# Two of four contexts loaded already transposed, with mean and root of the layer norm sent through DRAM onto all partitions

## What was changed

The host also gives contexts 2 and 3 transposed, features on partitions, and the kernel loads them in that form (one load of 384 KB each) over the tiles of two row copies that are no longer needed. The row copies are still loaded, for the statistics. GpSimd writes the root over the variance in `mv`; SyncE stores mean and root (128 x 6 numbers) to DRAM and loads them back broadcast onto all 128 partitions. VectorE subtracts the mean and multiplies by the root over the turned copy, 128x768, where before it made three operations of 128x256 on rows. ScalarE applies weight and bias from SBUF instead of PSUM. Contexts 0 and 1 are as before.

```diff
@@ -69,6 +69,8 @@
 FINAL = PAIRS_OF[-1][-LAST_PAIRS:]
 SUMMED_OF = PAIRS_OF[:-1] + [PAIRS_OF[-1][:-LAST_PAIRS]]
 NORM_AT = {0: 1, 2: 2, 4: 3}
+RAW = (2, 3)
+RAW_LOADED_AT, ROWS_STORED_AT, ROWS_LOADED_AT = 14, {2: 22, 3: 9}, {2: 24, 3: 10}
 RECIPROCAL_WITHIN = (1, 3, 5)
 ROWS_NORMED_AT = {3: 0, 6: 1, 7: 2}
 VECTOR_ROOTS = (0, 1)
@@ -119,7 +121,12 @@
 def turns(t):
-    return [t // 2 + 1] if t % 2 == 0 and t // 2 + 1 < E else []
+    return [t // 2 + 1] if t % 2 == 0 and t // 2 + 1 < E and t // 2 + 1 not in RAW else []
+
+
+def raw_turns(t):
+
+    return [t // 2 + 1] if t % 2 == 0 and t // 2 + 1 in RAW else []
 def rows_of(t):
@@ -307,6 +314,7 @@
 def program(nc, io, out):
     ff_copy = nc.dram_tensor("ff_copy", [P, FF_COLS], F32, kind="Internal").ap()
+    ctx_rows = nc.dram_tensor("ctx_rows", [len(RAW), SP_ * SC * 2], F32, kind="Internal").ap()
     with ExitStack() as ctx:
         arena = ctx.enter_context(nc.sbuf_tensor("arena", [P, 53000], F32))
         base = nc.sbuf_base - 53000 * 4
@@ -350,7 +358,11 @@
         ctxT_lo = [sb("ctxT_lo%d" % n, [P, KC, SKP], F32R) for n in range(2)]
         k_at = place["next"]
         keys = sb("keys", [P, PAIRS, SKP])
+        raw_at = place["next"]
         ctx_in += [sb("ctx_in%d" % n, [SP_, SC, DIM]) for n in (1, 2)]
+        raws_of_ctx, end = over(raw_at, *[("ctx_raw%d" % e, [P, KC, SKP], F32) for e in RAW])
+        ctx_raw = dict(zip(RAW, raws_of_ctx))
+        assert end <= place["next"]
         sums = sb("sums", [SP_, SUMS, 2, NQ])
         (folded_lo,), _ = over(place["next"], ("folded_lo", [P, GROUP, NQ], F32R))
         (blocks,), _ = over(place["next"], ("blocks", [P, P], F32))
@@ -378,6 +390,8 @@
         x1_n = sb("x1_n", [NQ, E, DIM])
         (xT,), end = over(x1_at, ("xT", [P, KC, E, P], F32))
         assert end <= place["next"]
+        (rows_of_ctx,), end = over(x1_at + 4 * DIM, ("rows_of_ctx", [P, SP_ * SC * 2], F32))
+        assert end <= place["next"]
         ident = sb("ident", [P, P])
         smalls = sb("smalls", [P, SMALLS])
         lnc_w, lnc_b, lnl_w, lnl_b, s1, s2, t1, t2, s3 = (smalls[:, SMALL_FIRST[n]:SMALL_FIRST[n] + SMALL_COLS[n]] for n in SMALL_COLS)
@@ -452,6 +466,9 @@
         x_normed, x_biased = sem("x_normed"), sem("x_biased")
         newton, column_newton, vector_newton = sem("newton"), sem("column_newton"), sem("vector_newton")
         ctx0_rstd, exp_loaded = sem("ctx0_rstd"), sem("exp_loaded")
+        raw_in = {e: sem("raw_in%d" % e) for e in RAW}
+        rows_stored, rows_in = sem("rows_stored"), sem("rows_in")
+        raw_centred, raw_normed, raw_shifted, raw_cut = (sem(n) for n in ("raw_centred", "raw_normed", "raw_shifted", "raw_cut"))
         unit_ready, act_emptied, dve_emptied = sem("unit_ready"), sem("act_emptied"), sem("dve_emptied")
         head_done, x_head, x_split = sem("head_done"), sem("x_head"), sem("x_split")
         scores_ready, exp_done, clipped = sem("scores_ready"), sem("exp_done"), sem("clipped")
@@ -529,8 +546,32 @@
                         sp.wait_ge(ctx_normed, SC * (e + 1 - len(ctx_in)))
                     sp.dma_start(ctx_in[e % len(ctx_in)][:], io["ctx"][e - 1]).then_inc(ctx_loaded[e], 16)
+                def load_raw(e):
+
+                    if e == RAW[0]:
+                        sp.wait_ge(ctx_normed, 2 * SC)
+                    else:
+                        sp.wait_ge(stats_done, 3 * SC)
+                    sp.dma_start(ctx_raw[e][:], io["ctx_turned"][RAW.index(e)]).then_inc(raw_in[e], 16)
+
+                def store_rows(e):
+
+                    sp.wait_ge(rstd_ready, e)
+                    sp.dma_start(ctx_rows[RAW.index(e)].rearrange("(p n) -> p n", p=SP_), mv[0:SP_].rearrange("p c k -> p (c k)")
+                                 ).then_inc(rows_stored, 16)
+
+                def load_rows(e):
+
+                    n = RAW.index(e)
+                    sp.wait_ge(rows_stored, 16 * (n + 1))
+                    sp.dma_start(rows_of_ctx[:], ctx_rows[n:n + 1].broadcast_to([P, SP_ * SC * 2])).then_inc(rows_in, 16)
+
                 def copy_ff(first, end):
                     for n in range(first // COPY, end // COPY):
+                        if n == RAW_LOADED_AT:
+                            load_raw(RAW[0])
+                        if n == ROWS_STORED_AT[RAW[0]]:
+                            store_rows(RAW[0])
                         lane = n % COPY_LANES
                         if n >= COPY_LANES:
@@ -545,6 +586,10 @@
                 def load_early():
                     for n in range(EARLY // LOAD):
+                        if n == ROWS_STORED_AT[RAW[1]]:
+                            store_rows(RAW[1])
+                        if n == ROWS_LOADED_AT[RAW[1]]:
+                            load_rows(RAW[1])
                         lane = n % LOAD_LANES
                         if n >= LOAD_LANES:
@@ -578,12 +623,14 @@
                 load_ctx(2)
                 load_ctx(3)
                 copy_ff(0, EARLY)
+                load_rows(RAW[0])
                 for n in KV_COLS:
                     sp.wait_ge(tails[n], 1)
                 sp.wait_ge(wo_cut, 2)
                 wait_ready(sp, ("Q", PAIRS - 1))
                 wait_copied(EARLY)
+                load_raw(RAW[1])
                 load_early()
                 copy_ff(EARLY, FF_COLS)
@@ -605,12 +652,12 @@
                 def roots(out, mean_var, n, ready, at_least, done):
                     pool.wait_ge(ready, at_least)
-                    inverse_root(nc, pool, out[:], mean_var[:, :, 1:2], [const[:, 0:n, k:k + 1] for k in range(3)],
+                    inverse_root(nc, pool, out, mean_var[:, :, 1:2], [const[:, 0:n, k:k + 1] for k in range(3)],
                                  [work[:, 0:n, k:k + 1] for k in range(3)], newton, NEWTON_OPS * roots_done["n"], done)
                     roots_done["n"] += 1
                 def ctx_roots(e):
-                    roots(rstd, mv, SC, mv_ready, SC * (e + 1), rstd_ready)
+                    roots(mv[:, :, 1:2], mv, SC, mv_ready, SC * (e + 1), rstd_ready)
                 nc.gpsimd.memset(ident[:], 0.0).then_inc(ident_set, 1)
                 pool.wait_ge(ident_set, 1)
@@ -689,8 +736,9 @@
                     spaces = [open_unit(("K", e, m)) for m in pairs]
                     for k in range(KC):
-                        if 0 in pairs:
-
+                        if 0 in pairs and e in RAW:
+                            pe.wait_ge(raw_cut, KC * RAW.index(e) + k + 1)
+                        elif 0 in pairs:
                             wait_emptied(pe, ("X", e, k), "D")
                         for m, ps in zip(pairs, spaces):
                             w = slice(m * P, (m + 1) * P)
@@ -1037,6 +1085,12 @@
                         nc.scalar.activation(ctx_f[:, k, :], bank(("X", e, k))[:, 0:SKP], ACT.Identity,
                                              scale=lnc_w[:, k:k + 1], bias=lnc_b[:, k:k + 1]).then_inc(act_emptied, 1)
+                def shift_raw(e):
+                    act.wait_ge(raw_normed, RAW.index(e) + 1)
+                    for k in range(KC):
+                        nc.scalar.activation(ctx_f[:, k, :], ctx_raw[e][:, k, :], ACT.Identity,
+                                             scale=lnc_w[:, k:k + 1], bias=lnc_b[:, k:k + 1]).then_inc(raw_shifted, 1)
+
                 def empty_first_ctx():
                     for n, k in enumerate((1, 0)):
@@ -1146,6 +1200,8 @@
                 for t in range(GROUPS):
                     if t and turns(t - 1):
                         empty_ctx(turns(t - 1)[0])
+                    if t and raw_turns(t - 1):
+                        shift_raw(raw_turns(t - 1)[0])
                     if t in LOOKS_BEFORE:
                         look_early(LOOKS_BEFORE[t])
                     for g in PAIRS_OF[t]:
@@ -1235,13 +1291,28 @@
                         nc.vector.tensor_scalar(ctx_n[:, c, :], ctx_in[e % len(ctx_in)][:, c, :], mv[0:SP_, c, 0:1], rstd[0:SP_, c, :],
                                                 ALU.subtract, ALU.mult).then_inc(ctx_normed, 1)
+                def normalise_raw(e):
+
+                    n = RAW.index(e)
+                    mean, root = (rows_of_ctx[:].rearrange("p (i c k) -> p k c i", c=SC, k=2)[:, k:k + 1].broadcast_to([P, KC, SC, SP_])
+                                  for k in range(2))
+                    columns = ctx_raw[e][:].rearrange("p k (c i) -> p k c i", c=SC)
+                    dve.wait_ge(raw_in[e], 16)
+                    dve.wait_ge(rows_in, 16 * (n + 1))
+                    nc.vector.tensor_tensor(columns, columns, mean, ALU.subtract).then_inc(raw_centred, 1)
+                    dve.wait_ge(raw_centred, n + 1)
+                    nc.vector.tensor_tensor(columns, columns, root, ALU.mult).then_inc(raw_normed, 1)
+
                 def split_ctx(e, chunks=range(KC)):
                     for k in chunks:
-                        wait_emptied(dve, ("X", e, k), "A")
+                        if e in RAW:
```

(12 more changed lines are left out.)

## The computation

```python
lat = layernorm(latents, ln_l_w, ln_l_b)
ctx = layernorm(context, ln_c_w, ln_c_b)      # context: 375 x 256 for each batch element
q = (lat @ Wq)...; k, v = jnp.split(ctx @ Wkv, 2, axis=-1)   # 16 heads of 64
attn = jnp.clip(jnp.einsum('bhnd,bhsd->bhns', q, k) * scale, -11.0, 11.0)
out = softmax(attn) @ v, through Wo + bo
x = x + out;  x = x + ffn(layernorm(x))       # gated 256 -> 1024, two 1024 x 1024 gelu layers, 1024 -> 256
```

## The kernel as it stood

| | |
|---|---|
| Median of 3 runs (lowest to highest) | 228.49 us (228.49 to 228.6) |
| The profiled execution, its time / span of its slowest core | 228.44 us / 226.6 us |
| PE (TensorE matmul) busy | 219.6 us, 97% |
| PEld (TensorE weight loads) busy | 200.0 us, 88% |
| DVE (VectorE) busy | 177.7 us, 78% |
| ACT (ScalarE) busy | 109.2 us, 48% |
| POOL (GpSimd) busy | 15.2 us, 7% |
| DVE in slices of 5.66 us: 62.3 to 68.0 us | 5 tenths |
| DVE, 73.6 to 96.3 us | 9 tenths in each of four slices |
| DVE, 96.3 to 102.0 us | 4 tenths |
| Transposes of the contexts (L674), all four | 24, mean near 273 ns each, overlapping |
| Normalising of rows (L1235) | 12, near 409 ns each |
| Transfers of the SyncE queue | 29.67 MB, 53.4% of 16 DMA engines |
| Share of the chain that ended last | PE 94%, DVE 2%, DMA 1% |

### One profiled run, no edit

How to read it: one execution, slowest core, us unless ns; L and a number is a source line. 1 busy time by engine, 2 the same in 40 slices (tenths; PEclk the granted TensorE clock), 3 DMA queues, 4 the chain that set the end, 5 groups by cost and what they waited for, 6 DMA issues and landing times.

```text
span 226.6 us, 5288 instructions; the slowest of 8 cores (225.7 to 226.6 us)
## 1 busy us (share of the span) xinstructions
PE 219.6 (97%) x2152; PEld 200.0 (88%) x2152; DVE 177.7 (78%) x387; ACT 109.2 (48%) x196; POOL 15.2 (7%) x50
## 2 busy tenths in 40 slices
PE   7999999999999999999999999999999999999991
PEld 7888898899899898998998997999999989999990
DVE  4998999999958999949979779955999943399431
ACT  3378687643534636488466696326751221222110
POOL 3000600000830022000000000000000000000000
PEclk9999999999999999999999999999999999999998
DMA  3999977777765687787888850699400000000002
GB/s 121 226 347 297 265 133 136 145 149 151 142 132 133 182 235 200 214 185 182 145 160 164 157 112 3 157 268 330 177 0 0 0 3 0 0 0 3 0 0 88
DMA packets 12874, 30.28 MB, mean 134 GB/s; under 512 B 1392, under 2 KB 2736, under 8 KB 12592
## 3 DMA queue, kind: packets, MB, share of 16 engines
q1 hardware_dynamic: 12560, 29.67, 53.4%
q10 hardware_dynamic: 288, 0.25, 0.3%
HBM read 29.45 MB, written 11.99 MB: 183 GB/s over the span
## 4 chain that ended last, share of the span: by engine, by line
PE 94%; DVE 2%; DMA 1%; issue 0%; DVEq 0%
PE banks L666 39%; PE banks L899 32%; PE banks L750 9%; PE banks L781 8%; DMA ctx_in<-in_ctx_dram 1%; PE banks L674 1%; PE banks L768 1%; PE banks L800 1%; PE banks L791 1%; PE banks L823 0%; DVE stats L1216 0%; PE banks L710 0%; PE banks L716 0%; PE banks L684 0%; PE banks L711 0%
## 5 line engine op out<-in xcount | busy, mean ns | idle before, releaser
L1202 ACT ACTIVATE full<-banks,smalls 128x448 f32<-128x448 f32 x16 | 10.0, 635 | 38.0 <-PE banks L899 29.1
L1096 ACT ACTIVATE probs<-banks 128x672 f32<-128x672 f32 x32 | 21.1, 734 | 12.0 <-PE banks L750 12.0
L1316 DVE RECIPROCAL oT<-banks 128x448 f32<-128x448 f32 (+1 forms) x8 | 22.2, 2774 | 2.2 <-PE banks L768 2.2
L899 PE MATMUL banks<-a_hi,ff_early 128*128 128x448 f32 x64 | 23.4, 366 | 0.0
L899 PE MATMUL banks<-b_lo,h 128*128 128x448 f32 x64 | 23.4, 365 | 0.0
L899 PE MATMUL banks<-b_hi,h 128*128 128x448 f32 x64 | 23.4, 365 | 0.0
L899 PE MATMUL banks<-a_lo,ff_early 128*128 128x448 f32 x64 | 23.3, 364 | 0.0
L1051 ACT COPY keys<-banks 128x375 f32<-128x375 f32 x32 | 15.0, 473 | 16.7 <-PE banks L666 16.7
L750 PE MATMUL banks<-q_full,keys 64*64 64x112 f32 x768 | 21.8, 260 | 0.3 <-issue 0.3
L750 PEld LDWEIGHTS banks<-q_full,keys 64*64 64x64 f32 x768 | 19.1, 133 | 2.6 <-issue 1.1
L1055 ACT COPY v<-banks 128x512 f32<-128x512 f32 x24 | 14.1, 588 | 13.9 <-PE banks L666 13.9
(11 more groups left out here) (178 smaller groups left out, 481.4 us busy)
## 6 DMA issues: line engine op xcount, KB each, us to landing
ff_copy<-in_ff_dram SPq DMA_DIRECT2D x44, 256.0 KB, 5.4
ff_early<-ff_copy SPq DMA_DIRECT2D x12, 512.0 KB, 5.1
h<-ff_copy SPq DMA_DIRECT2D x8, 512.0 KB, 10.3
ctx_in<-in_ctx_dram SPq DMA_DIRECT2D x3, 384.0 KB, 14.4
raw_q<-in_wq_dram SPq DMA_DIRECT2D x4, 256.0 KB, 9.1
raw_o<-in_wo_dram SPq DMA_DIRECT2D x1, 1024.0 KB, 13.9
w<-ff_copy SPq DMA_DIRECT2D x1, 1024.0 KB, 16.0
raw_kv_K<-in_wkv_K_dram SPq DMA_DIRECT2D x3, 256.0 KB, 9.1
```

The lines of the kernel that those rows point to most:

```text
L899: made = nc.tensor.matmul(ps, w_of(w[:, k, m * P:(m + 1) * P]), x_of(part[i][:, k, cols]), start=first and i == 0, stop=last and i == 1)
L1096: nc.scalar.activation(probs[:, g % PROBS].rearrange("p h c n -> p h (c n)"), banks[0:SP_, first:first + 2, 0:SC * NQ], ACT.Exp).then_inc( ...
L1202: nc.scalar.activation(full[:, m % 2, :], bank((name, m))[:, 0:ROWS], ACT.Gelu, scale=s[:, m:m + 1]).then_inc(act_emptied, 1)
L1316: nc.vector.reciprocal(rden[:, cols], bank(("S", t))[:, cols]).then_inc(rden_ready, 1)
```

## A guess before measuring

TensorE, 97% busy, was taken to bound this part: 228.5 us less 1.4 for removed transposes plus 3.2 for VectorE's delay reaching TensorE gave 230.3 us. Predicted 230.2 us, range 227.1 to 232.3.

## Measured

New time over old: 1.063, so slower.

The changed kernel takes 243.02 us (median of 4 runs, 242.8 to 244.1) against 228.55 us beside it: the ratio is 1.063, 95% interval 1.060 to 1.067. It is 14.5 us slower.

The account below looks back on a forecast made before the run.

Parts of the forecast that it names:

- Transposes removed, 1.4 us gained: On TensorE, six transposes in each of two groups go, paced by loads of 0.69 us per six: 1.4 us off.
- Round trip of the third context: Root there at 64.58 us; store about 3 us, broadcast load 3 us or a little more, rows there near 71 us.
- Each of VectorE's two passes at most 1.06 us: VectorE's subtraction and product over 768 columns, scaled from 0.62 us for 448 columns; turned copy normal near 72.7 us.
- 3.2 of 3.4 us reach TensorE: VectorE's reciprocal begins 3.4 us later; folds, before near 81.3 us, are wanted at 81.6 us, so some 3.2 us reach TensorE.
- The fourth context charged with nothing: VectorE idles near 97 us and the root is several microseconds earlier than its use, so no cost was added there.
- The way to the other side: Queue some 60% busy, small transfers 2 us each, normal copy near 70 us, nearly all 1.4 us kept: 227.2 us; faster 0.30.

## Afterwards

### Why the prediction was wrong

The forecast was 230.2 us (its sum 230.3), slower, with 232.3 us as its upper end; the kernel took 243.02 us against 228.55 us. The direction and the cause were right (VectorE stands in order for a round trip through DRAM, and TensorE with it). The sizes, the place where TensorE stops, and the nothing charged for the fourth context were not.

**The main cause of the measured outcome is VectorE's wait for mean and root on their way through DRAM.** With all transfers kept and only this wait taken away, the kernel took 234.0 us in place of 243.02; with store and load out of the queue as well, 227.1 us against 228.0 us of the kernel before. So all of the loss belongs to the round trip: nine microseconds to the wait, and what is left mostly to the feed-forward weights, which come late behind store and load in the queue.

Point by point:

- *Transposes removed, 1.4 us gained.* Nearly right: without the round trip the kernel gains 0.9 us (ratio 0.995, 0.994 to 0.997).
- *Round trip of the third context, 3 us for the store and a little over 3 us for the load, rows at 71 us.* This step failed. The store took 4.4 us and the load 8.8 us, rows at 78 us. I had only a copy of 256 KB that landed in 5.1 us, and put a dependent load of 384 KB under it; in the seven kernels with such loads they took 5.3 to 9.1 us. One repeated line as the source is not the reason (distinct lines: 9.1 us), and the copies put between store and load are a small part (without them: 7.2 us). The 3 us of the sum came near only one store (2.7 us) and no load.
- *Each of VectorE's two passes at most 1.06 us.* Mis-sized: 1.52 us. I scaled from an operation on adjacent elements, but mean and root are read with a step of six; with a step of one the pass took 0.95 us.
- *3.2 of 3.4 us reach TensorE, by way of the folds (sums that it wants near 81.6 us).* This step failed in its path. TensorE stopped ten microseconds sooner, at 71.35 us, at the first score product of the next group, whose PSUM bank VectorE empties behind the normalising. Of VectorE's 13.7 us of standing it lost 10.4 us there. I had read the order of VectorE's work but not whose bank the next product takes.
- *The clock.* Left out of the sum: the stop was long enough for the granted clock to fall to 0.50, and the products after it took 4.06 in place of 2.63 us.
- *The fourth context charged with nothing.* This step failed too. I took the idle time of VectorE near 97 us and the early root as room enough, but the root lay ready only 8.5 us before its use, and store and load took 12.4 us. With only the fourth context waiting, its store also stood behind nine weight loads in the queue, TensorE stopped for 10.6 us, and the kernel took 240.1 us. In the changed kernel its share looks small (3.2 us) only since the first stop had made everything else late too.
- *The way to the other side, 227.2 us,* needed small transfers of 2 us each. One store did land in 1.7 us, no load came near it (5.3 us at best). That its time is close to the 227.1 us of the kernel without any round trip is chance.

What stays open: why a load of 384 KB takes 7 to 9 us at that place, and how the lateness of the weights divides between the queue's waits and the bytes of the broadcast loads. Not tried: emptying the PSUM bank ahead of the normalising, and issuing store and load from another engine's queue.

### What to carry to other kernels

A value that goes out to DRAM and comes back is two landings in a row, each priced under the load of that stage, and here they came to 10 to 14 us for 3 KB of content; leave that much room between its making and its use, or keep it on the chip. Before you charge a wait of an in-order engine, list what stands behind it in its order and who takes the banks that this work empties. And do not add up stops from one trace: a first stop hides what a second would cost, so each has to be tried alone.

### What the runs showed of the hardware that was not expected

A store of 3 KB landed in 1.7 us at best and in 4.4 us in the changed kernel, and in up to 6.3 us in the other runs, though it carries next to nothing. The Trainium skill, "DMA: Bandwidth & Descriptors", section "Anatomy of one DMA — SWDGE (gpsimd) path", puts the fixed part of a DMA issued by GpSimd at about 2 us, most of it the receipt of the write. These stores went by SyncE's queue; the best is close to that figure, and most took twice as long or more beside the weight copies.

A queue that waits for an event delays everything behind it. With stores and broadcast loads in the queue, but nothing on VectorE waiting for them, SyncE stood for one root and two stored rows (12.5 us in all), and the second stage of weight copies started at 106.9 us in place of 95.1 us. Some 60 us further on, five of the eight cores waited 2.9 to 7.8 us for late weights, by which TensorE lost 6.0 us on the slowest, and the other three did not wait at all.
